# Additive attention over windows of 1024 queries instead of 512, with two plus two slot sets and a new order of the work

**Profile.** One profiled execution on the slowest core, in us unless ns is written; L12 is line 12 of the kernel. 1 busy time (PEld: TensorE's weight loads), 2 busy tenths in 40 slices (PEclk: granted clock), 3 DMA queues, 4 the chain that ended last, 5 costly groups with the idle time before them and its releaser, 6 DMA issues.

```text
span 1731.9 us, 26287 instructions; the slowest of 8 cores (1698.5 to 1731.9 us)
## 1 busy us (share of the span) xinstructions
PE 1380.6 (80%) x10140; PEld 617.3 (36%) x10140; DVE 1483.8 (86%) x2679; ACT 1316.9 (76%) x1413; POOL 589.5 (34%) x378
## 2 busy tenths in 40 slices
PE   5578887888878787869878887857788888887698
PEld 3355454443334233323333321312233222222266
DVE  6988788668989999988999999998899999998611
ACT  4333935868968887869988899978999999999300
POOL 1465675564646554541533333450000000000000
PEclk9799999999989998989999899988999999999766
DMA  3000000000000000000000000000322000000440
GB/s 90 0 1 19 1 19 1 7 19 7 1 19 7 0 1 19 7 1 1 19 1 1 1 14 1 14 1 1 152 65 106 7 19 7 26 1 1 177 146 25
DMA packets 10541, 43.57 MB, mean 25 GB/s; under 512 B 1200, under 2 KB 1200, under 8 KB 6960
## 3 DMA queue, kind: packets, MB, share of 16 engines
q1 hardware_dynamic: 10256, 41.36, 7.1%
q10 hardware_dynamic: 160, 0.52, 0.1%
HBM read 36.64 MB, written 5.24 MB: 24 GB/s over the span
## 4 chain that ended last, share of the span: by engine, by line
DVE 24%; ACT 15%; PE 12%; issue 11%; POOL 0%; DVEq 0%; POOLq 0%
DVE nh_slots_and_score_slots L1302 16%; ACT nh_slots_and_score_slots L889 11%; PE ps L985 4%; ACT nh_slots_and_score_slots L895 3%; PE ps L1219 2%; PE ps L1209 1%; DVE nh_slots_and_score_slots L1368 1%; DVE conv_small_buffers L1336 1%; PE ps L967 1%; ACT exp_scores L905 1%; DVE nh_slots_and_score_slots L1313 1%; PE ps L1008 1%; PE ps L1231 1%; PE ps L1024 1%; DVE context_and_exp_sums L1293 1%
## 5 line engine op out<-in xcount | busy, mean ns | idle before, releaser
L1302 DVE TENSOR_SCALAR nh_slots_and_score_slots<-p_normed_then_query_part,key_part 128x512 f32<-128x512 f32 (+7 forms) x1664 | 811.6, 561 | 51.0 <-PE ps L985 50.2
L889 ACT ACTIVATE nh_slots_and_score_slots<-nh_slots_and_score_slots 128x2048 f32<-128x2048 f32 (+7 forms) x416 | 721.6, 1805 | 81.9 <-DVE nh_slots_and_score_slots L1302 81.5
L985 PE MATMUL ps<-nh_slots_and_score_slots,packed 128*32 128x512 f32 (+3 forms) x4608 | 588.1, 595 | 176.0 <-ACT nh_slots_and_score_slots L889 126.1
L895 ACT ACTIVATE nh_slots_and_score_slots<-p_normed_then_query_part,key_part 128x512 f32<-128x512 f32 (+19 forms) x640 | 363.0, 638 | 2.0 <-DVE key_part L1462 2.0
L985 PEld LDWEIGHTS ps<-nh_slots_and_score_slots,packed 128*32 128x32 f32 x4608 | 104.0, 111 | 507.8 <-ACT nh_slots_and_score_slots L889 330.7
L835 POOL TENSOR_TENSOR context_and_exp_sums<-context_and_exp_sums,exp_scores 128x512 f32<-128x512 f32 (+3 forms) x78 | 120.4, 1544 | 378.8 <-ACT exp_scores L905 288.1
L1024 PE MATMUL ps<-e_twice,e_even_and_odd_blocks 64*128 64x256 f32 x1024 | 158.9, 432 | 52.3 <-DVE nh_slots_and_score_slots L1313 32.6
L866 POOL TENSOR_TENSOR token_rstd<-token_variance,minus_half 128x4 f32<-128x4 f32 x16 | 19.0, 1188 | 456.7 <-DVE token_variance L1434 456.7
L971 PE MATMUL ps<-nh_slots_and_score_slots,asm_tokens 128*128 128x256 f32 x608 | 158.0, 407 | 17.3 <-DVE asm_tokens L1514 11.2
L967 PE MATMUL ps<-exp_scores,normed_tokens 128*32 128x512 f32 (+3 forms) x1152 | 143.6, 571 | 7.8 <-DVE exp_scores L1279 4.8
L1024 PEld LDWEIGHTS ps<-e_twice,e_even_and_odd_blocks 64*128 64x128 f32 x1024 | 95.6, 202 | 140.1 <-DVE nh_slots_and_score_slots L1313 51.6
(11 more groups left out here) (186 smaller groups left out, 1367.2 us busy)
## 6 DMA issues: line engine op xcount, KB each, us to landing
nh_slots_and_score_slots<-in_up_w SPq DMA_DIRECT2D x7, 1024.0 KB, 11.2
y_scratch<-residual_chunks SPq DMA_DIRECT2D x16, 256.0 KB, 2.4
residual_chunks<-y_scratch SPq DMA_DIRECT2D x15, 256.0 KB, 3.0
p_normed_then_query_part<-in_x SPq DMA_DIRECT2D x4, 512.0 KB, 7.6
residual_chunks<-in_x SPq DMA_DIRECT2D x8, 256.0 KB, 4.1
more_score_slots<-in_up_w SPq DMA_DIRECT2D x2, 1024.0 KB, 8.2
conv_small_buffers<-in_up_w SPq DMA_DIRECT2D x2, 1024.0 KB, 16.1
nh_slots_and_score_slots<-in_down_w SPq DMA_DIRECT2D x2, 1024.0 KB, 13.5
```

Source lines behind the costliest of these rows:

```text
L889: nc.scalar.activation(z, z, ACT.Tanh).then_inc(s_th, 1)
L895: nc.scalar.activation(z[:, k, q:], F[:, CHUNK * blk.c + q:CHUNK * blk.c + CHUNK], ACT.Tanh, bias=KB[:, kg:kg + 1]).then_inc(s_th, 1)
L985: last = mm(PS[32 * k:32 * k + 32, blk.bank, blk.off:CHUNK], w2k[:, g, :], tanh_slots(R)[:, k, blk.off:], start=(g == 0), stop=(g == 3))
L1302: last = v.tensor_scalar(tanh_slots(R)[:, k, q:], F[:, CHUNK * blk.c + q:CHUNK * blk.c + CHUNK], KB[:, kg:kg + 1], None, ALU.add)
```

**Timings so far.**

| what | us |
|---|---|
| time, median of 3 runs (lowest to highest) | 1741.87 (1741.49 to 1742.0) |
| span of the profiled execution, slowest of 8 cores | 1731.9 (cores 1698.5 to 1731.9) |
| DVE (VectorE) busy | 1483.8 (86%) |
| PE (TensorE) busy | 1380.6 (80%) |
| ACT (ScalarE) busy | 1316.9 (76%) |
| POOL (GpSimd) busy | 589.5 (34%) |

**Reference program.**

```python
# layer 0: group norm, then softmax attention over all 4096 x 4096 pairs of an image
e1, e2, asm = prelu(w1 @ gn(x) + b1), prelu(w2 @ gn(x) + b2), prelu(wa @ gn(x) + ba)   # 64, 64, 128 channels
score = softmax(einsum('nci,ncj->nij', e1, e2), axis=2)
x = x + einsum('nij,ncj->nci', score, asm)
# layer 1a: additive attention, strictly causal (key j < query i)
t = tokens(x); h = layernorm(t)
s[i, j] = sum_a w2[a] * tanh(f[i, a] + g[j, a] + b1[a]) + b2       # a: 16 values; f, g = h @ W1 halves
e = exp(s) * (j < i);  t = t + (e / (sum_j e + 1e-10)) @ h
# layer 1b: experts that choose their tokens: 64 experts, top 8 tokens each by softmax over tokens
pooled = sum of the 8 tokens, weighted;  o = gelu(pooled @ W_up + b) @ W_down + b
t = t + scatter_add(weights * o)
```

**Patch.** The additive attention goes by five windows of 512, 512, 1024, 1024 and 1024 queries, in 84 blocks instead of 144. A block of the wide windows has twice the queries: tanh over 128x4096 (with Z) or 128x1024 (without), exp, mask, context and sums over up to 1024 columns, and matmuls in two halves of 512. A slot set is twice as large, and there are two of them instead of four while conv runs; from block 24 of 84 on (the last four blocks of window 2), two more sets lie where the conv score ring was, and their first use waits for the end of conv. There are two double PSUM banks and two exp buffers. ADDED is set anew: VectorE adds all groups of the last two windows (queries 2048 to 4095), none of window 2 (queries 1024 to 2047) and one group in four of the first two. Conv: SUB goes to VectorE in 72 tiles instead of 98, to GpSimd in the rest; CP goes to ScalarE in 80 tiles instead of 50. The planner's spans and ranks are new, and it takes a share of the port between VectorE and GpSimd as a slow-down instead of a wait. Four weight pieces that were loaded into the ring after conv now go into slot sets after the last TR.

```diff
-NEB = 3
+NEB = 2
-BUFS = 4
+BUFS = 2
-ADDED = (0, 1, 2, 2, 2, 3, 4, 4)
+WINDOWS = ((0, 1), (1, 1), (2, 2), (4, 2), (6, 2))
+ADDED = (1, 1, 0, 4, 4)
+WIDE = 2 * CHUNK
+LATE_BLOCK = 24
+LATE_BUFS = 4
...
+        self.c, chunks = WINDOWS[w]
+        self.width = CHUNK * chunks
+        self.end = self.c + chunks
+        self.opens, self.diag = jb == 0, jb >= PER * self.c
+        self.bank = 2 * (n % 2)
+        self.halves = [(h, max(self.off, CHUNK * h), CHUNK * h + CHUNK) for h in range(self.off // CHUNK, chunks)]
...
+def buffer_of(R):
+    return R % BUFS if R < 4 * LATE_BLOCK else R % LATE_BUFS
...
-SUB_V = ((0, 1, 2, 3, 4, 5, 6, 7), (0, 1, 2, 3, 4, 5, 6, 7), (1, 2, 3, 4, 5, 6, 7), (3, 6), (1, 4, 6), (1, 2, 4, 6, 7), (0, 1, 2, 3, 4, 5, 6, 7), (0, 1, 2, 3, 4, 5, 6, 7))
-CP_A = ((0, 1, 2, 3, 4, 5, 6, 7), (0, 2, 3, 5, 6), (1, 2, 3, 5, 6, 7), (1, 2, 3, 5, 6, 7), (), (), (), ())
+SUB_V = ((0, 1, 3, 4, 5), (1, 2, 5, 7), (0, 1, 5, 7), (2, 4, 5, 6, 7), (0, 4, 5, 6), (0, 2, 3), (0, 1, 4, 6, 7), (0, 1, 2, 3, 5, 6))
+CP_A = ((0, 1, 2, 3, 4, 5, 6, 7), (0, 1, 2, 3, 5, 6), (0, 1, 2, 3, 4, 5, 6, 7), (0, 2, 3, 4, 5), (0, 1, 2, 4, 7), (1,), (0, 2, 6), (1, 4, 5, 7))
...
-RANK = {"TR": 1.26, "C": 2.9, "QK": 1.75, "PV": 4.31, "T": 4.15, "Z": 0.26, "EX": 3.15, "D": 0, "Ev": 3.7, "CP": 2.63, "SUB": 1.83, "PS": 3.41, "Eq": 0, "L": 0.87}
+RANK = {"TR": 1.71, "C": 3.37, "QK": 0.86, "PV": 2.11, "T": 0, "Z": 0, "EX": 0, "D": 5.42, "Ev": 2.85, "CP": 1.15, "SUB": 2.66, "PS": 1.47, "Eq": 2.21, "L": 1.88}
...
-W_SLOTS = ["ring"] * 6 + ["keys"] * 2 + ["low"] + ["conv"] * 2 + ["ctx"] + ["early"] + ["slots"] * 5 + ["late"] + ["tokens"] * 2
+W_SLOTS = ["ring"] * 2 + ["keys"] * 2 + ["low"] + ["conv"] * 2 + ["ctx"] + ["early"] + ["slots"] * 9 + ["late"] + ["tokens"] * 2
...
             if blk.opens:
-                eng.wait_ge(s_wf, at["wf", ("L5", blk.c)])
-            if R >= BUFS:
-                eng.wait_ge(s_tr, R - BUFS + 1)
+                eng.wait_ge(s_wf, at["wf", ("L5", blk.end - 1)])
+            if last_in_buffer(R) is not None:
+                eng.wait_ge(s_tr, last_in_buffer(R) + 1)
+            elif buffer_of(R) >= BUFS:
+
+                eng.wait_ge(s_pv, NU)
+                eng.wait_ge(s_ps, NU)
...
-                for k in range(SLOTS):
-                    last = mm(PS[32 * k:32 * k + 32, blk.bank, blk.off:CHUNK], w2k[:, g, :],
-                              tanh_slots(R)[:, k, blk.off:], start=(g == 0), stop=(g == 3))
+                for h, lo, hi in blk.halves:
+                    for k in range(SLOTS):
+                        last = mm(PS[32 * k:32 * k + 32, blk.bank + h, lo - CHUNK * h:hi - CHUNK * h], w2k[:, g, :],
+                                  tanh_slots(R)[:, k, lo:hi], start=(g == 0), stop=(g == 3))
```

More of the change, by code:

```diff
@@ L52, with __init__, last_in_buffer @@
 class Block:
[L55 to L62, removed]
+    def __init__(self, n, w, jb):
+        self.n, self.w, self.jb = n, w, jb
+        self.c, chunks = WINDOWS[w]
[3 more added lines that the diff above has]
+        self.bank = 2 * (n % 2)
+        self.off = max(0, BLK * jb - CHUNK * self.c)
+        self.kept = self.c >= KEPT
+        self.halves = [(h, max(self.off, CHUNK * h), CHUNK * h + CHUNK) for h in range(self.off // CHUNK, chunks)]
     def added(self, g):
-        return g >= 4 - ADDED[self.c]
+        return g >= 4 - ADDED[self.w]
     def start(self, k, g):
         return max(0, KEYS * (16 * self.jb + 4 * k + g) - CHUNK * self.c)
+def buffer_of(R):
+    return R % BUFS if R < 4 * LATE_BLOCK else R % LATE_BUFS
+def last_in_buffer(R):
+    return max((r for r in range(max(0, R - 2 * LATE_BUFS), R) if buffer_of(r) == buffer_of(R)), default=None)
 def all_blocks():
     out = []
-    for c in range(NCH):
-        for jb in range(PER * (c + 1)):
-            out.append(Block(len(out), c, jb))
+    for w, (c, chunks) in enumerate(WINDOWS):
+        for jb in range(PER * (c + chunks)):
+            out.append(Block(len(out), w, jb))
     return out
@@ L109 @@
     FREE = {v: k for k, v in FILL.items()}
-    HOP = 0.12
+    HOP = 0.05
     TILED = {"TR": 1, "C": 1, "F3": 1, "FB": 1, "X2": 1, "QK": 2}
-    DRAIN = 0.16
+    DRAIN = 0.1
     def __init__(self):
@@ L122, in put @@
         assert me not in self.stages, me
+        span = SPAN.get((eng, kind), span)
+        late += LATE[eng]
         if eng == "PE":
@@ L200, in lay_out @@
                 span += self.DRAIN
+            if self.shares(me):
+                over = max(0.0, port["POOL" if e == "DVE" else "DVE"] - at)
+                rate = (0.33 if key[0] == "Z" else 0.5) if e == "DVE" else 0.7
+                span = span / rate if over * rate > span else span + over * (1 - rate)
+                port[e] = at + span
             clock[e] = at + span
-            if self.shares(me):
-                port[e] = at + span
             end = at + span + late
@@ L255, in plan @@
     blocks = all_blocks()
-    last_block = {x.c: x.n for x in blocks}
+    last_block = {c: x.n for x in blocks for c in range(x.c, x.end) if x.jb == PER * c + PER - 1}
     def sub(P):
@@ L269, in plan @@
             R = 4 * n + g
-            behind = [("DVE", "L5", c)] if x.opens else []
-            if R >= BUFS:
-                behind.append(("PE", "TR", R - BUFS))
-            w = CHUNK - x.start(0, g)
+            behind = [("DVE", "L5", x.end - 1)] if x.opens else []
+            if buffer_of(R) >= BUFS:
+                behind += [("PE", "PV", NU - 1), ("POOL", "PS", NU - 1)]
+            if last_in_buffer(R) is not None:
+                behind.append(("PE", "TR", last_in_buffer(R)))
+            w = x.width - x.start(0, g)
             if x.added(g):
@@ L276, in plan @@
                     z = put("DVE", "Z", (R, k), 0.13 + 0.521e-3 * w, behind if k == 0 else [z], RANK["Z"])
-                prior_t = put("ACT", "T", (R, SLOTS - 1), 0.1 + SLOTS * 0.833e-3 * w, [prior_t, z], RANK["T"])
+                prior_t = put("ACT", "T", (R, SLOTS - 1), 0.094 + SLOTS * 0.833e-3 * w, [prior_t, z], RANK["T"])
             else:
                 for k in range(SLOTS):
-                    prior_t = put("ACT", "T", (R, k), 0.19 + 0.833e-3 * (CHUNK - x.start(k, g)), behind + [prior_t], RANK["T"])
-            w = (CHUNK - x.off) / CHUNK
+                    prior_t = put("ACT", "T", (R, k), 0.186 + 0.833e-3 * (x.width - x.start(k, g)), behind + [prior_t], RANK["T"])
+            w = (x.width - x.off) / CHUNK
             behind = [prior_t, prior_tr]
             if g == 0:
-                behind.append(("DVE", "Ev", NCH - 1) if n < 4 else ("ACT", "E", n - 4) if blocks[n - 4].kept else ("DVE", "C", n - 4))
-            prior_tr = put("PE", "TR", (R,), 0.08 + 0.86 * w, behind, RANK["TR"])
+                behind.append(("DVE", "Ev", NCH - 1) if n < 2 else ("ACT", "E", n - 2) if blocks[n - 2].kept else ("DVE", "C", n - 2))
+            prior_tr = put("PE", "TR", (R,), 0.02 + 0.858 * w, behind, RANK["TR"])
         behind = [("PE", "TR", 4 * n + 3), prior_e]
@@ L295, in plan @@
             if x.opens:
-                done += [("DVE", "MX", NU - 1), copied(NU - 1), ("DVE", "F1", NCH - 1), ("DVE", "FA", c - 1) if c > KEPT else None]
-            put("PE", "C", (n,), 0.35 + 0.86 * w, done, RANK["C"])
+                done += [("DVE", "MX", NU - 1), copied(NU - 1), ("DVE", "F1", NCH - 1)]
+            if n == last_block[KEPT] + 1:
+                done.append(("DVE", "FA", KEPT))
+            put("PE", "C", (n,), 0.02 + 1.77 * w, done, RANK["C"])
             continue
-        put("PE", "C", (n,), 0.08 + 0.86 * w, done, RANK["C"])
-        behind = [("PE", "C", n), ("DVE", "C", n - 1) if not x.opens else ("DVE", "FAd", c - PER) if c >= PER else None]
-        put("DVE", "C", (n,), 0.05 + 0.6 * w, behind, 1)
+        put("PE", "C", (n,), 0.02 + 0.858 * w, done, RANK["C"])
+        behind = [("PE", "C", n), ("DVE", "C", n - 1) if not x.opens else ("DVE", "FAd", x.end - 1 - PER) if x.end > PER else None]
+        put("DVE", "C", (n,), 0.07 + 0.53 * w, behind, 1)
         if x.opens and c < PER:
-            done.append(("DVE", "Eq", PER + c))
-        behind = done[:1] + done[2:] + [("POOL", "D", n - 1) if not x.opens else ("PE", "FA", c - PER) if c >= PER else None]
+            done.append(("DVE", "Eq", PER + x.end - 1))
+        behind = done[:1] + done[2:] + [("POOL", "D", n - 1) if not x.opens else ("PE", "FA", x.end - 1 - PER) if x.end > PER else None]
         put("POOL", "D", (n,), 0.05 + 1.25 * w, behind, RANK["D"])
@@ L566, in hybrid_kernel @@
         HALFW = EPG * HID
-        WS = [RX[:, 0:HALFW], RX[:, HALFW:2 * HALFW]] + [S[:, HALFW * i:HALFW * i + HALFW] for i in range(4, 8)]
+        WS = [RX[:, 0:HALFW], RX[:, HALFW:2 * HALFW]]
         WS += [E2P[:, :], E1[:, HALFW:], F[:, 0:HALFW], CV[:, 0:HALFW], CV[:, HALFW:], ACC, xt[:, 0:HALFW]]
-        WS += [S[:, HALFW * i:HALFW * i + HALFW] for i in range(4)] + [F[:, HALFW:]]
+        WS += [S[:, HALFW * i:HALFW * i + HALFW] for i in range(8)] + [F[:, HALFW:]]
```

(54 more changed lines are left out.)

37 lines of the change are left out of this document (19 added, 18 removed), and 8 rows, old and new, of the table SPAN.

**Forecast.** TensorE was to bound conv and ScalarE the stretch after it: 815 + 20 + 725 + 125 = 1685 us of span, 10 more as timed, 15 perhaps given back, so 1680 us, range 1620 to 1745.

**Outcome.** Change in run time: -2.6%.

The changed kernel takes 1695.68 us (median of 4 runs, 1691.97 to 1699.46), the kernel before 1741.93 us beside it: ratio 0.974, 95% interval 0.971 to 0.9769, so 46 us less. The profiled execution took 1692.69 us for a span of 1690.9 us on its slowest core. A few executions on the chip had one half of the chip at a lower clock; comparisons leave them out, and for the one kernel whose profiled execution was of this kind (ADDED 2 in window 2) all numbers are those of core 5, in the other half.

What follows compares the result with a forecast made beforehand.

Steps and rivals of the forecast that it cites:

- moving Z out of conv: Conv stage: VectorE, fullest at 94 to 98 us of 100, loses nearly all Z; conv ends near 815 us.
- 0.2 us saved on ScalarE for 512 queries: After conv: one 128x4096 tanh replaces two of 128x2048, so 512 queries cost 7.4 us instead of 7.6.
- VectorE should not take over: After conv: VectorE's Z count halves per query, so ScalarE should keep setting the pace.
- 725 us were forecast: After conv: time for queries 2048 to 4095, paced by ScalarE at 7.4 us per block worth.
- The weight of 98 blocks: After conv: 104 blocks of 512 queries, diagonal ones shorter, counted as together worth about 98.
- an end at 815 us: Conv: about 40 attention blocks leave, 245 us at TensorE's share, so conv ends at 815 instead of 1060 us.
- 20 us of window 2 after it: Between conv and the last two windows: window 2's last blocks add about 20 us.
- its old share of 81 us of 100: Conv: TensorE's 81% busy share, used to turn 200 us of busy time that leaves into 245 us.
- TensorE as the pace of conv: Conv: TensorE then the fullest engine, its departing work setting the end near 815 us.
- 125 were forecast: Last stretch: gate and experts keep some 120 us, plus 5 for the sixth chunk's late residual.
- 10 were added for it: Whole kernel: timed result taken as 10 us over the 1685 us span.
- a better mix of copies and subtractions: Whole kernel: may give back 15 us, bringing the forecast to 1680 us.

Runs made afterwards that it cites:

- ADDED 2 in window 2: The changed kernel with VectorE adding half of window 2's groups (ADDED 2 instead of 0), ranks searched again: 1728.9 us, ratio 0.994.

**Why the prediction was right, and where its steps were not.**

The forecast was 1680 us (1620 to 1745), faster with 0.84. It came out at 1695.7 us: the direction and the range held. The mechanism held only in part, and the closeness is partly luck. The forecast drew the gain from moving Z out of conv and from 0.2 us saved on ScalarE for 512 queries; the runs give it to a new order of the instructions and to wide instructions on two engines. And its errors in conv and behind it had opposite signs.

**The main cause.** The 46 us have two main sources, and the move of work between engines is not one by itself. First, the order: the kernel before with only the planner's new spans, port rule and newly searched ranks took 1715.2 us, ratio 0.9848, about 26 us less, with the work of the engines as before. Second, the width: with 512-query blocks and all else of the change the kernel took 1728.8 us, so going to 1024 queries is worth 33 us. The division of the work (Z after conv, other SUB and CP tables) lies between these two: with narrow blocks it made the kernel 14 us slower. With wide blocks a part of it is needed: giving the queries 1024 to 2047 their old share of Z back cost 33 us. So the three prices hold for this sequence of steps; the new width under the old planner was not run. The ranks had to be searched for each of these kernels, so some us of each step may be the luck of a schedule; that was not tested apart.

**What width saves.** It saves instructions on both engines that run full after conv: against narrow blocks with the same division of the work, ScalarE is busy 1276 instead of 1341 us and VectorE 1307 instead of 1420. In the changed kernel, with its order kept, cutting each tanh over four slots in two cost 19 us (1714.5 us), cutting each Z in two 62 us (1757.3 us). Together that is more than the 33 us of width. One reason is that wide blocks have a price too: the first part of the span (conv and the queries below 2048) took 823 us with them and 788 us with narrow ones, perhaps since window 2 opens only when two chunks are ready, perhaps for want of slot sets. Another may be that the order was not searched again for the cut instructions. The forecast put down ScalarE's saving and only said that VectorE should not take over, though VectorE had been at 99 us of 100 beside a full ScalarE in the kernel before (1450 to 1550 us). With narrow blocks it did take over in queries 2048 to 3071, at 97 to 99 us of 100.

The Trainium skill, "Perfetto Trace Analysis", section "Optimizing Scalar/DVE Operations", gives some 93 ns per ScalarE instruction on SBUF and 60 ns per VectorE instruction, and advises larger operations where an engine is saturated. The trace agrees for ScalarE (92 ns for each added tanh). For VectorE it does not: each added Z cost 140 ns over the whole span, and in window 4, where GpSimd has next to nothing to do, 2 x 307.8 / 769 us for two halves against 261.6 / 384 us for one whole, which is 119 ns. These are busy times, in which overlapping instructions count once. The measurement decides.

**After conv: 725 us were forecast, 745 us measured** (826 to 1571 us). The whole blocks came out as forecast, 7.35 us per 512 queries against 7.4. The weight of 98 blocks, which took diagonal blocks by their area, was too small: their fixed costs stay (a tanh over 128x416 took 551 ns, one over 128x4096 3632 ns). And ScalarE was idle for 10 of the 745 us, most of it between 1050 and 1150 us, where window 3 ends and ScalarE was at 94 us of 100.

**Conv: an end at 815 us was forecast, with 20 us of window 2 after it.** The last QK came just before 750 us and the last exp of conv at 780 us, but window 2 ran on to 823 us. Conv was faster than forecast, which turned TensorE's saved work into time at its old share of 81 us of 100 where the share rose to 90; and the rest of window 2 was longer, so that the sum of 835 us missed by only 12. That is two errors that cancel.

**TensorE as the pace of conv: wrong.** The forecast reckoned the length of conv from TensorE's work, and TensorE was indeed the fullest engine (90 us of 100 from 450 to 750 us). But with half of the matmuls of conv's numerator (PV) left out, TensorE was busy 97 us less up to 757 us (core 5 of both kernels), the first part ended only 9 us earlier and the time fell by 8 us. A busy share near 90% did not make it the limit. What does set the pace there is not settled: on the slowest core no engine is over 93 us of 100, and ScalarE's waits are spread over conv scores, subtractions and slot sets. That VectorE must not carry Z beside conv does hold: giving window 2 its old share of Z back made the first part 43 us longer and the kernel 33 us slower, the tanh waiting 66 us for Z.

**The rest.** The gate and experts took 119 us where 125 were forecast. The time stood 2 us over the span in the profiled execution, where 10 were added for it. The 15 us for "a better mix of copies and subtractions" had no row behind them; the order of the instructions, worth 26 us even for the old kernel, was not a term at all.

**Where the large change went.** Conv ends 300 us earlier, and the last 1024 queries begin 13 us earlier. ScalarE's idle time is 415 us before and after, so the span is shorter by just ScalarE's saved busy time, 41 us. That is no explanation: the new order alone brought the idle time down to 390 us, narrow blocks with the new division left 386, and wide blocks put some 30 us of waiting back. Moving Z out of conv moved attention from beside conv to behind it; only what an engine no longer has to do, or no longer waits for, came off the end.

**What to carry to other kernels.**

When a statically ordered kernel changes its tiling and its planner at once, time the old kernel under the new planner first: here that alone gave 1.5%, more than half of the result. The engine with the highest busy share is a candidate for the limit, not a finding; taking work from it and nothing else shows at little cost whether the end moves. Before making instructions wider, count what each full engine pays per instruction, and what the wider block must wait for before it can begin.

**What the runs showed of the hardware.**

Two things were unexpected. GpSimd's sum over 128x1024 takes 2679 ns in window 3 (queries 2048 to 3071) of the kernel after, and 5332 ns when each Z of VectorE beside it is cut in two, with the same data on both engines:

```profile
L877 POOL TENSOR_TENSOR context_and_exp_sums<-context_and_exp_sums,exp_scores 128x1024 f32<-128x1024 f32 x16 | 42.9, 2679 | 191.2 <-ACT exp_scores L948 178.6 <-DVE exp_scores L1329 12.5
```

So a denser row of short VectorE instructions held GpSimd up for longer, not for shorter. Whether it is their shortness or the missing gaps was not separated: VectorE was busy 95% of window 3 with whole Z and 98% with halves. The Trainium skill, "SBUF — State Buffer", section "Who interferes with whom", says that the two engines share a port pair, and that of two instructions that need it the first holds it whole while the other is blocked. The 2679 and 5332 ns for the same sum agree with that in kind; no run here shows the lock itself.

And which core is the slowest is decided to a large part by the clock that TensorE is granted in the last stretch, with gate and experts. Core 4 and core 5 of one execution of the kernel before, with the same 684 matmuls (length, busy time and instructions of PE, PEld, DVE, ACT and POOL, then clock and DMA):

```profile
1616.10:1731.90 115.80, 96.36 (x684) 61.16 (x684) 32.85 (x81) 9.25 (x16) 1.01 (x1) 0.65 0.38 130
1606.30:1698.50 92.20, 72.58 (x684) 47.74 (x684) 32.84 (x81) 9.26 (x16) 1.01 (x1) 0.84 0.47 163
```

At 0.65 TensorE is busy 24 us longer than at 0.84, and the stretch is 24 us longer; why the cores differ the rows do not tell. Beside conv the clock matters less: from 50 to 757 us it was between 0.86 and 0.94 on the cores of the kernel after, and the first part ended between 814 and 826 us on all of them.

With half of PV left out the clock of that stretch was 0.86 to 0.88 on all cores. Since two cores of the kernel after had 0.86 with all of PV, this run does not show that less work brought a lower clock.
